# A vision transformer on eight cores: 128 token columns for the value products, 128 keys for the transposes, three weight loads in flight

## What was changed

`uT`, `xc` and `xn` get 63 more columns behind their 130, set to zero once. Every value product takes 128 columns of its operand from the image's first token on: for image 0 these are its 65 and 63 of image 1, for image 1 its 65 and the 63 beyond (of the other chunk, or the zeros). It writes 128 partitions, of which only the first 65 are read, as before. Each transpose of a block of 65 keys takes 128 columns of `P`, but for the last of a half, and writes 128 partitions. A load of weights is issued only when the load three before it has arrived.

```diff
+IN_FLIGHT = 3
...
-        uT = sb("uT", [128, 2, T])
-        xc = sb("xc", [128, 2, T])
+        def with_room(name):
+            flat = sb(name, [128, 2 * T + 128 - N])
+            return flat, flat[:, 0:2 * T].rearrange("p (c t) -> p c t", c=2)
+        def tokens128(flat, c, i, r=slice(0, 128)):
+            return flat[r, c * T + i * N:c * T + i * N + 128]
+        uT_flat, uT = with_room("uT")
+        xc_flat, xc = with_room("xc")
-        xn = sb("xn", [128, 2, T])
+        xn_flat, xn = with_room("xn")
...
                 if k >= RING:
                     sp.wait_ge(*last_use(k - RING))
+                if k >= IN_FLIGHT:
+                    sp.wait_ge(s_w[(k - IN_FLIGHT) % RING], ARRIVED[LOADS[k - IN_FLIGHT]])
...
+            for flat in (uT_flat, xc_flat, xn_flat):
+                pool.memset(flat[:, 2 * T:], 0.0).then_inc(c_room, 1)
...
             def values(b, w):
-                    dst, n = bank[0:N, b, i * D:(i + 1) * D], slice(i * N, (i + 1) * N)
-                    mm(dst, uT[:, 0, n], w[:, 0:D], True, False)
-                    last = mm(dst, uT[:, 1, n], w[:, D:2 * D], False, True)
+                    dst = bank[:, b, i * D:(i + 1) * D]
+                    mm(dst, tokens128(uT_flat, 0, i), w[:, 0:D], True, False)
+                    last = mm(dst, tokens128(uT_flat, 1, i), w[:, D:2 * D], False, True)
...
             def values_of(i):              # likewise, from xc_flat
...
+            pe.wait_ge(c_room, 3)
             values_of(0)
...
             def transposed(layer, h):
-                        last = pe.transpose(bank[0:N, 2 * h + r, j * 128:(j + 1) * 128], P[:, h, at:at + N], ident)
+                        n = N if r * FH + j == HB - 1 else 128
+                        last = pe.transpose(bank[0:n, 2 * h + r, j * 128:(j + 1) * 128], P[:, h, at:at + n], ident)
...
                 def values0(h, i):
-                    mm(bank[0:N, VBANK[h][i], 0:F // 2], xn[:, 0, i * N:(i + 1) * N], wv[:, h * F // 2:(h + 1) * F // 2],
+                    mm(bank[:, VBANK[h][i], 0:F // 2], tokens128(xn_flat, 0, i), wv[:, h * F // 2:(h + 1) * F // 2],
                        True, False)
                 def values1(i):
-                        mm(bank[0:N, VBANK[h][i], 0:F // 2], xn[r, 1, i * N:(i + 1) * N], wv[r, F:F + F // 2],
+                        mm(bank[:, VBANK[h][i], 0:F // 2], tokens128(xn_flat, 1, i, r), wv[r, F:F + F // 2],
                            False, True).then_inc(v_full.sem, 1)
```

More of the change, by code:

```diff
@@ L310, in vit_tower @@
         c_mem = sem("c_mem")
+        c_room = sem("c_room")
         c_cls = sem("c_cls")
@@ L1450, in values_of @@
             def values_of(i):
-                dst, n = bank[0:N, 2, i * D:(i + 1) * D], slice(i * N, (i + 1) * N)
-                mm(dst, xc[:, 0, n], w[:, 2 * HEADS * HP:2 * HEADS * HP + D], True, False)
-                return mm(dst, xc[:, 1, n], w[:, 2 * HEADS * HP + D:2 * HEADS * HP + 2 * D], False, True)
+                dst = bank[:, 2, i * D:(i + 1) * D]
+                mm(dst, tokens128(xc_flat, 0, i), w[:, 2 * HEADS * HP:2 * HEADS * HP + D], True, False)
+                return mm(dst, tokens128(xc_flat, 1, i), w[:, 2 * HEADS * HP + D:2 * HEADS * HP + 2 * D], False, True)
+            pe.wait_ge(c_room, 3)
             values_of(0)
```

## The computation

```python
for i in range(4):                                    # the T5 layers
    nx = t5_layer_norm(h, ln1[i])
    q, k, v = ((nx @ w).reshape(b, s, 12, 64) for w in (attn_q[i], attn_k[i], attn_v[i]))
    attn = softmax(einsum('bqhd,bkhd->bhqk', q, k) + bias)
    h = h + einsum('bhqk,bkhd->bqhd', attn, v).reshape(b, s, 768) @ attn_o[i]
    nx = t5_layer_norm(h, ln2[i])
    y = relu(nx @ ffn_wi[i]) @ ffn_wo[i]
    if i in (1, 3):
        y = y + moe_ffn(nx, ...)                      # 8 experts, top 2
    h = h + y
```

## Baseline

| | before |
|---|---|
| time, median of 3 runs | 273.82 us (273.72 to 279.71) |
| profiled execution, its own time | 272.15 us |
| its span (slowest core, core 4) | 270.6 us |
| busy: TensorE / weight loads of TensorE | 252.3 us (93%) / 212.6 us (79%) |
| busy: VectorE / ScalarE / GpSimd | 94.0 / 82.1 / 59.3 us |
| weights read | 41.25 MB, mean 153 GB/s |
| GB/s in the slices from 54 to 74 us | 365, 313, 331 |
| GB/s in the slice from 74 to 81 us | 79 |
| median time of a 576 KB load, issue to landing | 7.3 us (x43) |
| chain that ended last | PE 77%, DVE 6%, issue 6%, DMA 3%, POOL 2%, ACT 2% |
| TensorE's idle time for a DMA | 1.5 us, once |

### Profiler output for the unedited kernel

One profiled execution on the slowest core, in us unless ns is written; L12 is line 12 of the kernel. 1 busy time (PEld: TensorE's weight loads), 2 busy tenths in 40 slices (PEclk: granted clock), 3 DMA queues, 4 the chain that ended last, 5 costly groups with the idle time before them and its releaser, 6 DMA issues.

```text
span 270.6 us, 7704 instructions; the slowest of 8 cores (266.1 to 270.6 us)
## 1 busy us (share of the span) xinstructions
PE 252.3 (93%) x2951; PEld 212.6 (79%) x2951; DVE 94.0 (35%) x298; ACT 82.1 (30%) x208; POOL 59.3 (22%) x102
## 2 busy tenths in 40 slices
PE   7799987899699999999999999999999989999995
PEld 7788973698258899999847974889999976689774
DVE  3336224434432521211363336353121134422351
ACT  2134123322232413221242333242322251252360
POOL 8100045113411032311340153003231403000010
PEclk9999999999779999999999999999999999999999
DMA  6899989999924839989553954442930000000000
GB/s 126 249 224 213 238 213 257 263 365 313 331 79 140 206 95 242 235 214 336 199 176 90 262 184 169 139 126 57 313 102 2 1 2 0 2 2 0 2 4 15
DMA packets 27091, 41.84 MB, mean 155 GB/s; under 512 B 11920, under 2 KB 19216, under 8 KB 27056
## 3 DMA queue, kind: packets, MB, share of 16 engines
q1 hardware_dynamic: 26912, 41.16, 54.0%
q10 hardware_dynamic: 144, 0.20, 0.2%
HBM read 41.25 MB, written 0.10 MB: 153 GB/s over the span
## 4 chain that ended last, share of the span: by engine, by line
PE 77%; DVE 6%; issue 6%; DMA 3%; POOL 2%; ACT 2%; SPq 0%; DVEq 0%; ACTq 0%; POOLq 0%
PE bank L1308 75%; DMA ring<-in_weights 3%; PE bank L1594 2%; POOL big L638 2%; DVE big L1084 1%; DVE sm L1095 1%; ACT big L797 1%; ACT class_P L814 0%; DVE mx L1090 0%; POOL ug_next L606 0%; ACT rstd L705 0%; ACT rstd L707 0%; DVE xn L965 0%; PE bank L1828 0%; DVE class_P L1125 0%
## 5 line engine op out<-in xcount | busy, mean ns | idle before, releaser
L1308 PE MATMUL bank<-big,ring 128*128 128x130 f32 (+3 forms) x668 | 66.6, 278 | 0.2
L1308 PEld LDWEIGHTS bank<-big,ring 128*128 128x128 f32 (+1 forms) x668 | 60.8, 169 | 4.7 <-issue 2.8
L1308 PE MATMUL bank<-xn,ring 128*128 128x130 f32 (+1 forms) x384 | 35.2, 279 | 0.0
L1308 PEld LDWEIGHTS bank<-xn,ring 128*128 128x128 f32 (+1 forms) x384 | 33.4, 189 | 1.0
L1308 PE MATMUL bank<-ug,ring 128*128 128x130 f32 (+1 forms) x288 | 30.8, 287 | 0.5 <-DVE ug L1047 0.5
L671 POOL TENSOR_TENSOR big<-big 128x390 f32<-128x390 f32 x16 | 17.7, 1117 | 60.6 <-ACT big L851 31.8
L1308 PEld LDWEIGHTS bank<-ug,ring 128*128 128x128 f32 (+1 forms) x288 | 26.5, 189 | 3.7 <-issue 1.5
L1173 DVE TENSOR_TENSOR big<-big 128x390 f32<-128x390 f32 x16 | 12.1, 766 | 42.5 <-ACT big L851 35.7
L1308 PE MATMUL bank<-mean_of 128*128 128x128 f32 x150 | 24.4, 307 | 1.6 <-DVE in_half L916 1.6
L851 ACT ACTIVATE big<-bank 128x390 f32<-128x390 f32 x32 | 13.8, 501 | 36.4 <-PE bank L1308 36.4
L1308 PEld LDWEIGHTS bank<-mean_of 128*128 128x128 f32 x150 | 21.1, 214 | 3.7 <-issue 2.8
(11 more groups left out here) (222 smaller groups left out, 294.0 us busy)
## 6 DMA issues: line engine op xcount, KB each, us to landing
ring<-in_weights SPq DMA_DIRECT2D x43, 576.0 KB, 7.3
ring<-in_weights SPq DMA_DIRECT2D x16, 384.0 KB, 6.6
ring<-in_weights SPq DMA_DIRECT2D x5, 480.0 KB, 4.6
ring<-in_weights SPq DMA_DIRECT2D x8, 288.0 KB, 4.8
ring<-in_weights SPq DMA_DIRECT2D x9, 192.0 KB, 4.5
ring<-in_weights SPq DMA_DIRECT2D x10, 96.0 KB, 5.2
ring<-in_weights SPq DMA_DIRECT2D x12, 48.0 KB, 4.8
ring<-in_weights SPq DMA_DIRECT2D x1, 292.0 KB, 2.7
```

What stands on the lines that cost most here:

```text
L1308: return pe.matmul(dst, lhs, rhs, start=start, stop=stop)
```

## On the chip

The kernel now needs 1.2% more time.

| | before | after |
|---|---|---|
| median time, 20 runs each | 275.86 us | 274.38 us |
| lowest and highest run | 270.23, 309.99 us | 272.95, 278.32 us |
| ratio after / before | | 1.0122, 95% interval 1.0088 to 1.0156 |
| profiled execution: time, span | 272.15, 270.6 us (core 4) | 275.69, 274.2 us (core 2) |

The change made the kernel 1.2% slower by the ratio, where 1.3% faster was forecast, and its 274.38 us lie above the range.

What follows compares the result with a forecast made beforehand. TensorE, busy for 93% of the span, was taken to bound the kernel. Gains of 1.3 + 1.2 + 1.2 = 3.7 us led from 273.8 to 270.1 us; likeliest 270.2 us, range 266.8 to 273.8.

Steps and rivals of the forecast that it cites:

- Columns, 1.3 us forecast: Value products and transposes: 128 stationary columns instead of 65 save about 37 ns a record in products; together 1.3 us.
- The limit shortens the pause in layer 1 by half, 1.2 us: Layer 1's class scores: about half of 2.47 us of "issue", read as instruction fetch behind weights, goes, 1.2 us.
- A shorter pause saves clock, 1.2 us: Slowest core: of 3.5 us lost against full clock speed, a shorter pause in layer 1 saves 1.2 us.
- The queue's new waits are hidden: Weight loads: no weight waited for after the chain's first, MoE layers reached with the ring ahead; no cost expected.
- The forecast's way to a slower kernel: Expert layers: three loads don't keep transfers dense, the ring runs dry, waits and lost clock make it 277 us.

Runs made afterwards that it cites:

- the three kernels with held loads: Changed kernel with weight loads held from q0 (median 272.32 us), from q0 and w2_1_1 (272.61 us), or from v0 and w1_1_3 (267.52 us).

## Review

### Why the prediction was wrong

The forecast was 3.7 us of gain, added up from 1.3 us for the columns, 1.2 us for a shorter pause in layer 1 and 1.2 us of clock. The ratio says 1.2% slower. None of the three terms came as forecast, and the main cause of the loss is one that the sum left out: with the limit of three loads the fetch of TensorE's instructions ahead of 26.6 us started at 25.2 us instead of 23.9 us in the mean, TensorE paused longer for it, and behind the long pauses it ran at half clock (1.2 of 2.4 GHz).

**Columns, 1.3 us forecast: wrong.** The prediction compared two products with 192 moving columns, 175 ns a record with 128 stationary columns and 212 ns with 65, and put the 37 ns down to the columns. With 128 columns the wide value products take 21.2 us where they took 20.2, on cores with the full clock; six transposes on the chain of waits take 0.85 us where they took 0.84, and the product that had served as the slow example went from 1.7 to 1.8 us. From layer 0 to the pause in layer 1 TensorE came 0.3 to 0.4 us faster through its work, which is all the gain that the records show. With the columns alone changed the ratio is 0.9978 (0.9905 to 1.0052). The two products compared differed in more than that one number, in where they stand and in what runs around them; taking the whole difference for one cause was the mistake.

**The limit shortens the pause in layer 1 by half, 1.2 us: wrong.** That pause was read rightly as a fetch of instructions late behind weight traffic. But a limit of three loads doesn't quiet the traffic: three loads of 576 KB are still 1.7 MB on their way. From 66 to 69 us the weights came at 313 GB/s in the mean of eight cores before and at 288 after. In the profiled executions the distance between the two records at that place was 2.12 us in the mean of eight cores before and 1.88 us after, where it is 0.04 us without a pause. In the Trainium skill, "DMA: Bandwidth & Descriptors", section "Queues, rings and completion order", a DMA engine takes turns between queues only at packet boundaries and drains a whole packet of one queue first. By that rule a fetch would wait for what one engine has begun and not for the whole backlog, which would fit a limit that helps little; no run here isolates it.

**What the prediction missed, and the main cause of the loss: the same kind of pause at a second place.** In the first attention TensorE goes through 87 records in 2.2 us and needs the next 16 KB of instructions at 26.6 us. Even before, a core paused there for 1.0 us. With the limit the weights come in another rhythm: from 24 to 26 us they came at 256 GB/s in the mean instead of 167. The fetch started at 25.2 us in the mean instead of 23.9 us, and the mean distance between the records on both sides of that place grew from 0.35 to 1.00 us. The limit alone on the old kernel gave 1.06 and 1.76 us, the columns alone 0.43 us. In the Trainium skill, "Runtime: NRT & Kernel Launch", section "Instruction fetch mechanics", instructions come in blocks of 16 KB, 256 of them, and crossing a block is mostly hidden. The trace agrees on the size (24 packets, 0.39 MB) and not on the cost: at these two places TensorE paused for up to 2.8 us.

**A shorter pause saves clock, 1.2 us: right mechanism, wrong sign.** Behind the pause of 1.93 us on the slowest core the granted clock was 0.64 for 9.6 us, and the stretch around the pause took 5.0 us more than before. Over all runs under 280 us 40% of the cores had a clock under 0.985 after the change, 16% before; with the limit alone it was 43%, with the columns alone 19%. (The 16% are from other sessions than the 40%, and from the same ones as the other two.) Cores without lost clock hardly changed: those with a clock of at least 0.998 had 266.0 us before and 266.6 us after, in the mean. At the old place, in layer 1, the change did save clock in the profiled executions: 17.0 us at half clock over eight cores before, 10.2 us after. But behind the pause at 26.6 us there were none before and 20.5 us after. The time is that of the slowest of eight cores, so a pause that hits two cores of eight sets it.

**The queue's new waits are hidden: right for the weights alone.** TensorE's wait for a transfer was 1.6 us after, 1.5 us before, once each. What the waits did to the fetches of instructions the prediction weighed only as a gain. The forecast's way to a slower kernel, a ring that runs dry in the expert layers, did not come.

**What shows the cause.** With the changed kernel's loads held back at both fetches, so that the weight queue was empty for 3 to 5 us at the first and for 6 to 9 us at the second, no core paused, every clock was at least 0.998, and the kernel took 267.5 us: ratio 0.981 (0.972 to 0.990) to the kernel before. This shows what the pauses and the clock behind them cost together, the pause in layer 1 included, which the kernel before had too. That the change made the first one worse is shown by the limit alone, which had 43% of the cores under a clock of 0.985 and spans of 269.2 us a core, beside 19% and 267.7 us with the columns alone. The same idea with the first hold too early also removed the pauses, but made layer 0 wait 3.1 us for its weights; it took 272.3 us. Two things stay open. The first is how the limit makes the fetch late: the denser weights at 24 to 26 us fit it, but no run changed them alone, and with the columns alone one core paused 1.9 us at no more than 207 GB/s. The second is how much of the loss the limit makes on the slowest core: alone it gave a ratio of 1.0042 (0.9996 to 1.0088), the columns alone gave 0.9978, and both together gave 1.0122 (1.0088 to 1.0156), which the two do not clearly add up to.

### What to carry to other kernels

A long pause of TensorE in the middle of equal matmuls, with "issue" as its releaser and heavy DMA traffic, was a fetch of instructions here at both places. Look for its 16 KB packet on the instruction queue, on every core, and at each place where small matmuls run fast. What helped was a gap in the weight traffic of 3 to 5 us at the first place, with loads that had slack; the limit on loads in flight left none ahead of the fetch. Put too early, the hold made TensorE wait about 3 us for weights. And when cores with the same work differ by 8 us, compare their clocks and pauses before any duration of an operation.

### What the runs showed of the hardware that was not expected

- TensorE went on 1.2 to 1.6 us after the packet of instructions had ended, so a fetch must be over well before its block is needed: it began at 22.8 us in the mean in the run without pauses, for a need at 26.6 us.
- In the three kernels with held loads the fetch needed behind record 328 started while TensorE was at record 212 to 218; before the change at record 216 to 291, after it at 242 to 310.
- A pause for instructions of about 2 us was followed by 3.4 to 13.7 us at 1.2 of 2.4 GHz on some cores and by none on others. Before the change a pause of 2.1 us in layer 1 (core 2) cost no clock, one of 2.5 us (core 4) was followed by 6.8 us at half clock.
- 128 instead of 65 stationary columns made the float32 products with 384 moving columns longer, from 500 to 518 ns a record on 128 rows and from 509 to 535 ns on 64 rows at full clock, and left six transposes on the chain at 0.84 and 0.85 us.
- Half clock, seen in the trace: from the pause at 26.6 us to record 446, work in which all cores with the full clock took 11.5 us, the changed kernel's core 2 took 14.5 us and its core 4 took 16.7 us.
